# Attention and feed-forward: the two heads of a pair at partitions 0-63 and 64-127 in the second score pass

**Profiler page.** How to read it: one execution, slowest core, us unless ns; L and a number is a source line. 1 busy time by engine, 2 the same in 40 slices (tenths; PEclk the granted TensorE clock), 3 DMA queues, 4 the chain that set the end, 5 groups by cost and what they waited for, 6 DMA issues and landing times.

```text
span 518.5 us, 6374 instructions
## 1 busy us (share of the span) xinstructions
PE 417.6 (81%) x2096; PEld 268.0 (52%) x2096; DVE 335.7 (65%) x930; ACT 283.2 (55%) x529; POOL 127.6 (25%) x146
## 2 busy tenths in 40 slices
PE   1616787899679989997779999997899899889656
PEld 1313353456346756664356656574357656545524
DVE  5796356458975685659966685479845866752423
ACT  3214254437556496638556587457374776486143
POOL 6453000101731122204432303216221304102210
PEclk9956599799989999999989999999799999999858
DMA  7005105010500105200502032302302050100101
GB/s 251 1 10 111 43 1 123 4 53 3 123 3 31 55 13 112 96 3 1 123 1 84 2 81 44 96 2 53 72 1 83 3 124 3 42 3 2 42 0 40
DMA packets 16608, 25.11 MB, mean 48 GB/s; under 512 B 2240, under 2 KB 8768, under 8 KB 16576
## 3 DMA queue, kind: packets, MB, share of 16 engines
q1 hardware_dynamic: 14720, 19.20, 15.2%
q0 software_dynamic: 1040, 3.67, 2.1%
q10 hardware_dynamic: 816, 1.84, 0.9%
HBM read 7.40 MB, written 4.19 MB: 22 GB/s over the span
## 4 chain that ended last, share of the span: by engine, by line
PE 55%; DVE 22%; ACT 14%; DMA 3%; issue 2%; SPq 2%; POOL 0%; POOLq 0%; DVEq 0%; ACTq 0%
PE ps_w L276 8%; PE ps_b L347 7%; PE ps_o L383 5%; PE ps_o L380 4%; ACT e L618 4%; PE ps_a L368 4%; PE ps_w L418 4%; DVE nmax L885 3%; PE ps_w L285 3%; PE ps_w L269 3%; PE ps_w L316 3%; PE ps_w L287 3%; PE ps_w L286 3%; PE ps_w L331 3%; PE ps_a L372 2%
## 5 line engine op out<-in xcount | busy, mean ns | idle before, releaser
L885 DVE TENSOR_REDUCE nmax<-ps_b 128x2 f32<-128x308 f32 x256 | 110.4, 472 | 58.4 <-PE ps_b L347 54.6
L347 PE MATMUL ps_b<-kb,xq 98*128 98x308 f32 x256 | 83.7, 387 | 17.3 <-DVE nmax L885 12.8
L618 ACT ACTIVATE e<-ps_a 128x512 f32<-128x512 f32 x160 | 84.8, 613 | 20.1 <-PE ps_a L372 10.8
L347 PEld LDWEIGHTS ps_b<-kb,xq 98*128 98x128 f32 x256 | 47.2, 197 | 56.3 <-DVE nmax L885 38.1
L368 PE MATMUL ps_a<-xq,kb 102*128 102x512 f32 x128 | 47.4, 452 | 13.9 <-ACT e L618 10.2
L622 ACT ACTIVATE osb<-ps_o 128x512 f32<-128x512 f32 x32 | 19.1, 597 | 51.3 <-PE ps_o L383 51.3
L1084 POOL TENSOR_TENSOR nm<-mv,minus_one 128x4 f32<-128x4 f32 x17 | 3.3, 196 | 168.1 <-DVE mv L803 168.1
L1117 POOL TENSOR_TENSOR qh<-xd,ot 128x1024 fp32r<-128x1024 f32 x7 | 16.5, 2355 | 97.9 <-ACT ot L666 79.2
L901 DVE RECIPROCAL rl<-ps_o 128x16 f32<-128x16 f32 x32 | 8.2, 256 | 46.8 <-PE ps_o L391 46.8
L418 PE MATMUL ps_w<-xk,w 128*128 128x512 f32 x64 | 33.1, 645 | 6.2 <-DVE ql L835 3.2
L368 PEld LDWEIGHTS ps_a<-xq,kb 102*128 102x128 f32 x128 | 23.0, 193 | 28.2 <-ACT e L618 20.3
(11 more groups left out here) (135 smaller groups left out, 888.1 us busy)
## 6 DMA issues: line engine op xcount, KB each, us to landing
xq<-qh SPq DMA_DIRECT2D x64, 128.0 KB, 2.4
x_in<-x SPq DMA_DIRECT2D x9, 512.0 KB, 3.5
xq<-ql SPq DMA_DIRECT2D x32, 128.0 KB, 2.4
out<-rt POOLq DMA_DIRECT2D x7, 512.0 KB, 3.4
w<-weights ACTq DMA_DIRECT2D x1, 1024.0 KB, 9.7
xq<-ct SPq DMA_DIRECT2D x64, 8.0 KB
cx<-context SPq DMA_DIRECT2D x4, 154.0 KB, 3.5
w<-weights ACTq DMA_DIRECT2D x1, 512.0 KB, 5.2
```

The source lines that it names most:

```text
L347: pe.matmul(ps_b[:, u % 2, 0:2 * M].rearrange("p (a m) -> p a m", a=2), xq[0:ROW_MAX, par, g, P * j:P * j + P], kb[0:ROW_MAX, t // 2 % 2, ...
L618: nc.scalar.activation(e[:, n % 10, :], ps_a[:, n % 3, :], ACT.Exp).then_inc(e_ready, 1)
L885: dve.tensor_reduce(nmax[:, u // 2, 2 * (u % 2):2 * (u % 2) + 2], ps_b[:, u % 2, 0:2 * M].rearrange("p (a m) -> p a m", a=2), AX_X, ALU.ma ...
```

**Starting point.**

- time, median of 3 runs: 522.39 us (522.05 to 524.24)
- the profiled execution's own time: 520.33 us
- its span: 518.5 us
- mean granted TensorE clock: 0.932
- busy: PE, PEld, DVE, ACT, POOL: 81%, 52%, 65%, 55%, 25%
- chain that ended last: PE 55%, DVE 22%, ACT 14%, DMA 3%, issue 2%, SPq 2%
- second score pass, the 128 matmuls of single heads (L368): busy 47.4 us
- first score pass (L347): busy 83.7 us
- exponentials (L618): busy 84.8 us

**Task.**

```python
q = (layernorm(x) @ Wq.T).reshape(B, N, H, D).transpose(0, 2, 1, 3)      # B 4, N 1024, H 16, D 16
k = (ctx @ Wk.T).reshape(B, M, H, D).transpose(0, 2, 1, 3)               # M 154
v = (ctx @ Wv.T).reshape(B, M, H, D).transpose(0, 2, 1, 3)
q = _layernorm(q, ln_g, ln_b) * SCALE                                    # over the 16 channels of a head
k = _layernorm(k, ln_g, ln_b)
attn = jax.nn.softmax(jnp.einsum('bhnd,bhmd->bhnm', q, k), axis=-1)
out = jnp.einsum('bhnm,bhmd->bhnd', attn, v)
x = x + out.transpose(0, 2, 1, 3).reshape(B, N, C) @ Wp.T + bp
x = x + ffn(layernorm(x))       # sigmoid(xr @ W_r.T) * (square(relu(xk @ W_k.T)) @ W_v.T)
```

**Modification.** The stack of a pair grows from 102 to 128 rows: the first head's in partitions 0 to 63, the second's in 64 to 127. In the second pass each head is a matmul of its own 64 rows, and the two of a pair are issued one behind the other once both PSUM buffers are free. Both use one set of stacked keys `ka`, and the first pass a masked copy of it, `kb`, made with a per-partition scale `own`. The tile of the remaining 26 keys of four heads (`attend_rest`) uses all 128 rows. Keys of a sequence are transposed in three tiles in place of five. `stack_queries` issues transfers of 16 rows in place of 32. Rows of constants are filled by two transfers at the start, and some weights are loaded into another buffer to make room.

```diff
-ROW_HI, ROW_HI2, ROW_LO, ROW_ONE, ROW_MAX, ROWS = 0, 32, 64, 96, 98, 102
+HALF = P // 2
+ROW_HI, ROW_HI2, ROW_LO, ROW_ONE, ROW_MAX = (0, 80), (16, 96), (32, 112), (60, 66), 62
...
             def stack_queries(t, par):
                 wait(sp, qh_ready, KC * (t + 1))
-                for row, src in ((ROW_HI, qh[:, :, :].bitcast(F32)), (ROW_HI2, qh[:, :, :].bitcast(F32)), (ROW_LO, ql)):
+                for rows, src in ((ROW_HI, qh[:, :, :].bitcast(F32)), (ROW_HI2, qh[:, :, :].bitcast(F32)), (ROW_LO, ql)):
                     if src is ql:
                         wait(sp, ql_ready, KC * (t + 1))
                     for r in range(4):
-                        sp.dma_start(xq[row:row + 32, par, r:G:4, :].bitcast(F32),
-                                     src[32 * r:32 * r + 32, :, :]).then_inc(stacked, 16)
+                        for a, row in enumerate(rows):
+                            sp.dma_start(xq[row:row + D, par, r:G:4, :].bitcast(F32),
+                                         src[32 * r + D * a:32 * r + D * a + D, :, :]).then_inc(stacked, 16)
...
                     pe.matmul(ps_b[:, u % 2, 0:2 * M].rearrange("p (a m) -> p a m", a=2),
-                              xq[0:ROW_MAX, par, g, P * j:P * j + P], kb[0:ROW_MAX, t // 2 % 2, g, :, 0:M],
+                              xq[:, par, g, P * j:P * j + P], kb[:, t // 2 % 2, g, :, 0:M],
                               start=True, stop=True).then_inc(b_ready, 1)
...
-            def attend(t, par, first, last):
...
+            def attend_pair(t, par, gr, i):
+                n, g = 5 * gr + 2 * i, 2 * gr + i
+                pe.wait_ge(max_placed[i], 16 * (GROUPS * t + gr + 1))
+                tile_free(t, n)
+                tile_free(t, n + 1)
+                for a in range(2):
+                    rows_ = slice(HALF * a, HALF * a + HALF)
+                    pe.matmul(ps_a[:, (n + a) % 3, :], ka[rows_, t // 2 % 2, g, :], xq[rows_, par, g, :],
+                              start=True, stop=True).then_inc(a_ready, 1)
+
+            def attend_rest(t, par, gr):
+                n = 5 * gr + 4
+                tile_free(t, n)
+                for g in (2 * gr, 2 * gr + 1):
+                    done = pe.matmul(ps_a[:, n % 3, :], kr[:, t // 2 % 2, g, :], xq[:, par, g, :],
+                                     start=(g == 2 * gr), stop=(g == 2 * gr + 1))
+                done.then_inc(a_ready, 1)
...
+            def keys_stacked(b):
+                wait(act, a_ready, EXPS * (2 * b - 2))
+                for n in range(2):
+                    act.wait_ge(kt_ready, KEY_TILES * b + n + 1)
+                    pairs = ps_w[:, n, :].rearrange("p (g m) -> p g m", m=P)
+                    nc.scalar.activation(ka[:, b % 2, 4 * n:4 * n + 4, :], pairs, ACT.Copy)
+                    for a in range(2):
+                        done = nc.scalar.activation(kb[:, b % 2, 4 * n:4 * n + 4, a, 0:M0], pairs, ACT.Copy,
+                                                    scale=own[:, a:a + 1])
                     done.then_inc(kt_copied, 1)
...
```

More of the change, by code:

```diff
@@ L41 @@
 SLOT = 32
-KPAD = M + 6
-ROW_HI, ROW_HI2, ROW_LO, ROW_ONE, ROW_MAX, ROWS = 0, 32, 64, 96, 98, 102
-WQ, WK, WV, WP, FR, FK, FV = range(7)
+KPAD = M
+HALF = P // 2
+ROW_HI, ROW_HI2, ROW_LO, ROW_ONE, ROW_MAX = (0, 80), (16, 96), (32, 112), (60, 66), 62
+FILL0, FILL1 = 48, 80
+WQ, WK, WV, FR, FK = range(5)
 NW = 7
+HBM_WP, HBM_FR, HBM_FV = 3, 4, 6
 AUX_MU_R, AUX_MU_K, AUX_G, AUX_B, AUX_BP, AUX_ID = 0, 2, 4, 20, 36, 36 + C
@@ L104, in xattn_ffn @@
         kb = sb("kb", [P, 2, G, 2, KPAD], F32R)
+        ka = sb("ka", [P, 2, G, P], F32R)
+        own = sb("own", [P, 2])
         kr = sb("kr", [P, 2, G, P], F32R)
@@ L107, in xattn_ffn @@
         vr = sb("vr", [P, 2, GROUPS, P])
-        ks = sb("ks", [P, G, 2, ROWS])
-        ksr = sb("ksr", [P, GROUPS, ROWS])
+        ks = sb("ks", [P, G, P])
+        ksr = sb("ksr", [P, GROUPS, P])
         kf = sb("kf", [P, 2, C])
@@ L149, in xattn_ffn, with split_source @@
         ps_w = ps("ps_w", [P, 2, T])
+        def split_source(n):
+            return xd[:, n, :].rearrange("p (k c) -> p k c", c=C)
         def sems(text):
@@ L182, in xattn_ffn @@
             "r_ready tanh_ready gate_ready kv2_ready gated out_ready stored xn2_half_ready last_ready last_stored")
-        ZEROED = 14
+        ZEROED = 13
+        STACKED = 16 * 24
         Q_STEPS = 10
         KP_STEPS = 3
+        KEY_TILES = 3
         QH, KH = J * H, 2 * H
@@ L241, in _ @@
                 load_x(t, t)
+            sp.wait_ge(ones_made, 1)
+            for par in range(2):
+                sp.dma_start(xq[FILL0:FILL1, par].bitcast(F32),
+                             osb[0:FILL1 - FILL0, :].unsqueeze(1).broadcast_to([FILL1 - FILL0, G, T])).then_inc(filled, 16)
             sp.dma_start(aux_sb[:, :], aux).then_inc(aux_in, 16)
@@ L320, in keys, with keys_transposed @@
                     reader[ch] = [(v_copied, b + 1)]
[L322 to L327, removed]
+            def keys_transposed(b):
+                pe.wait_ge(ks_ready, b + 1)
+                for n in range(KEY_TILES):
                     free(n % 2)
                     for h in range(4):
-                        source = ks[:, 2 * n + h // 2, h % 2, :] if n < 4 else ksr[:, h, :]
-                        done = pe.transpose(ps_w[0:ROWS, n % 2, P * h:P * h + P], source, ident)
+                        source = ks[:, 4 * n + h, :] if n < 2 else ksr[:, h, :]
+                        done = pe.transpose(ps_w[:, n % 2, P * h:P * h + P], source, ident)
                     done.then_inc(kt_ready, 1)
-                    reader[n % 2] = [(kt_copied, 5 * b + n + 1)]
+                    reader[n % 2] = [(kt_copied, KEY_TILES * b + n + 1)]
             def score_units(t, b, par, gr, first, last):
@@ L340, in score_units @@
                         wait(pe, ct_copied, m)
+                        if m == 0:
+                            pe.wait_ge(filled, 32)
                         if gr == 0:
-                            pe.wait_ge(stacked, 16 * 12 * (t + 1))
-                            pe.wait_ge(kt_copied, 5 * (t // 2 + 1))
+                            pe.wait_ge(stacked, STACKED * (t + 1))
+                            pe.wait_ge(kt_copied, KEY_TILES * (t // 2 + 1))
                     if u >= 2:
@@ L355, in maxima_transposed, with tile_free @@
                 last.then_inc(ct_ready, 1)
-            def attend(t, par, first, last):
[L360 to L374, removed]
+            def tile_free(t, n):
+                wait(pe, e_ready, EXPS * t + ((-1, 0, -2)[n] if n < 3 else n - 2))
+            def attend_pair(t, par, gr, i):
[14 more added lines that the diff above has]
+                done.then_inc(a_ready, 1)
             def weigh_values(t, par, gr):
@@ L439, in one_round @@
                     o_transposed(t - 1)
-                attend(t, par, 0, 3)
+                attend_pair(t, par, 0, 0)
+                attend_pair(t, par, 0, 1)
                 score_units(t, b, par, 1, 2, 3)
-                attend(t, par, 4, 4)
+                attend_rest(t, par, 0)
                 score_units(t, b, par, 1, 4, 5)
@@ L461, in one_round @@
                     queries(t + 1, 0)
-                attend(t, par, 5, 7)
+                attend_pair(t, par, 1, 0)
                 if prepare:
                     queries(t + 1, 1)
+                attend_pair(t, par, 1, 1)
                 score_units(t, b, par, 2, 2, 3)
-                attend(t, par, 8, 9)
+                attend_rest(t, par, 1)
                 score_units(t, b, par, 2, 4, 7)
@@ L476, in one_round @@
                     q_transposed(t + 1)
-                attend(t, par, 10, 13)
+                attend_pair(t, par, 2, 0)
+                attend_pair(t, par, 2, 1)
                 if finish:
@@ L483, in one_round @@
                 score_units(t, b, par, 3, 4, 5)
-                attend(t, par, 14, 14)
+                attend_rest(t, par, 2)
                 score_units(t, b, par, 3, 6, 7)
@@ L491, in one_round @@
                 if prepare and par == 1:
-                    keys_transposed(b, 0, 4)
+                    keys_transposed(b)
                 if finish:
@@ L497, in one_round @@
                     score_units(t + 1, b, 1 - par, 0, 0, 1)
-                attend(t, par, 15, 18)
+                attend_pair(t, par, 3, 0)
+                attend_pair(t, par, 3, 1)
                 if prepare:
                     score_units(t + 1, b, 1 - par, 0, 2, 3)
-                attend(t, par, 19, 19)
+                attend_rest(t, par, 3)
                 if prepare:
@@ L522, in _ @@
             q_transposed(0)
-            keys_transposed(0, 0, 4)
+            keys_transposed(0)
             score_units(0, 0, 0, 0, 0, UNITS - 1)
@@ L583, in keys_copy @@
                 nc.scalar.activation(kt[:, :, :], ps_w[:, :, 0:C], ACT.Square).then_inc(kf_copied, 1)
[L585 to L604, removed]
-                    done.then_inc(kt_copied, 1)
@@ new lines, in keys_stacked @@
```

(62 more changed lines are left out.)

11 lines of the change are left out of this document (5 added, 6 removed).

**Effect.**

| | before | changed |
|---|---|---|
| time, median | 522.45 us (522.05 to 524.24) | 575.12 us (574.08 to 579.21) |
| ratio | | 1.102, interval 1.096 to 1.107 |
| span of the profiled execution | 518.5 us | 573.1 us |
| mean granted TensorE clock | 0.932 | 0.878 |

What follows compares the result with a forecast made beforehand. No engine alone was taken to set the pace (ScalarE does in the second score pass); the SyncE queue adds delay. 522.4 + 19 (four rounds) + 6.7 (start) - 4 (credit) = 544, less about 1: 543 us, range 532 to 551.

Steps and rivals of the forecast that it cites:

- The price of an issue is fixed: SyncE queue: each stacking transfer costs the same issue time whatever its size, so 24 take about 15.5 us instead of 7.8.
- About 4.7 us late in each of four rounds, hidden in rounds with new keys, 6.7 late at the start: Stacking delays group 3's maxima in rounds 0, 2, 4, 6, 19 us together, and the first scores by 6.7 us.
- The slots that the pairs save lie in a wait: Second score pass: the second pair waits for the first exponential to free its buffer, so saved TensorE slots mostly gain nothing.
- A credit of 4 us for kept slots, fewer transposes and fewer copies on VectorE: Groups with other matmuls between heads keep part of a slot; with 8 fewer key transposes and fewer copies, 4 us gained.
- Engines that catch up during the stalls give back about 1 us: During the stalls behind stacking, engines catch up on work, taking about 1 us off the summed 544 us.

**Why the direction was right and the size wrong.**

The measured outcome is 575.1 us against 522.4, 52.7 slower. The main cause is SyncE's queue: with nothing but the stacking transfers cut in two, 24 issues in place of 12 and the same bytes, the kernel before took 548.4 us against 523.8, 24.6 us slower. The rest, 26.7 us (575.1 against 548.4), is what the other parts of the change cost on top of that: the order of matmuls, the copies of keys, the fill of constants and, as far as the traces tell, the pairs. The forecast of 543 us (532 to 551) had credited them with a gain of 4 us.

- **The price of an issue is fixed: right.** 16 rows cost 593 ns where 32 rows cost 598, so stacking holds the queue 15.3 us in place of 7.8. The Trainium skill, "DMA: Bandwidth & Descriptors", Rules for kernel authors, advises to join many small transfers into a large one; the trace agrees: 128 KB and 8 KB hold the queue nearly equally long here, 598 and 578 ns.
- **About 4.7 us late in each of four rounds, hidden in rounds with new keys, 6.7 late at the start: right in the sum, 25.7 against 24.6 us, but by luck, as two errors cancel.** With the transfers alone those four rounds lost 29.8 us, 7.4 each. In round 2 of the changed kernel the next round's first scores, which wait for the stacked queries, come 4.8 late; the forecast had named the pass behind them, which needs the last maxima. The clock granted behind the stall is 0.52, and from the first to the last of these scores it takes 7.0 us in place of 4.8; with TensorE kept busy in the stall, at a clock of 1.0, it took 5.2. Rounds with new keys gave back 5.7 us: GpSimd's split, held up by the late stacking, no longer ran beside VectorE's key stacking (0.22 us in place of 2.31). The start lost 7.1 us.
- **The slots that the pairs save lie in a wait: right, but there is hardly a slot to save.** In group 2 of round 2 the second pair starts 1.56 us behind the first (214.44 to 216.00), when an exponential has freed its buffer. The two matmuls of a pair run side by side (0.49 us for one and for both), yet the pair holds TensorE 0.42 us (262.80 to 263.22) where two single heads of 102 rows, 0.24 us apart, would hold it 0.47; and one 64-row matmul alone, with the old order put back in group 1, held it 0.43. The Trainium skill, "TensorEngine Tiling (Array Packing)", Key Properties, says that a change of tiling mode drains the engine; the trace agrees in so far as one 64-row matmul among taller ones holds it as long as two. The steps to a pair's neighbours are longer too, 0.31 and 0.32 us where these matmuls of queries follow each other at 0.22. So among other matmuls a pair comes to about 0.62 us, an estimate, and is dearer than the two heads that it replaces.
- **A credit of 4 us for kept slots, fewer transposes and fewer copies on VectorE: wrong, and the step that failed.** In place of the gain, the parts besides the transfers cost 26.7 us. What the fewer copies on VectorE gave was not measured alone.
  - *Order in group 1, where a part of a slot should be kept.* The third head now stands behind half of the next round's queries. This order alone, on the kernel before, cost 8.6 us (532.2 against 523.6). In the changed kernel the stretch from group 1's to group 2's maxima took 12.56 us in place of 11.75 in the two rounds where TensorE's granted clock stayed at 1.0, as the third exponential waits, and some 14 in five rounds where the clock fell after the longer idle (1.20 us in place of 0.93).
  - *Keys.* Fewer transposes, but at least three copies by ScalarE of each PSUM tile, and TensorE waits for them: 5.8, 6.8 and 5.8 us from the first transpose to the first scores in the three rounds with new keys, in place of 4.8 or 4.9 in the kernel before with its transfers cut in two. With the second masked copy left out for two of four sequences (and the other two parts mended) it was 4.7 in the two rounds concerned, and the time fell from 563.3 to 560.1 us. The forecast had these copies only as something that eats part of the credit.
  - *The fill, not counted at all.* Two transfers of constants ahead of the small inputs in the queue moved the first matmul from 10.5 to 17.1 us. Issued behind these inputs, the kernel took 569.8 us in place of 575.1.
  - *The pairs.* The stretch from group 0's to group 1's maxima, with two pairs and no change of order, took 12.9 us in the rounds without new keys in place of 12.5, and did so (once 12.6) in every kernel measured with pairs and in none without. That fits the price of a pair; no run takes the pairs alone out.
- **Engines that catch up during the stalls give back about 1 us: mis-sized.** The rounds with new keys gave back 5.7 us, by the collision that fell away, and the stalls themselves cost more than their length, by the clock behind them. Keeping TensorE at work in the stalls held its clock at 1.0 behind the stall of round 2 and shortened the four stages by 7.9 us in all; yet the kernel took 575.9 us, as the time was lost again in other stages (3.2 us of it in group 1, where the clock now fell in seven rounds in place of five).

The parts do not add. With the transfers halved in later rounds the four stages gave back 20.9 us, yet the kernel only 5.7, as the collision of GpSimd and VectorE came back; with the order in group 1 restored that stage lost its excess of 12.6 us, and the kernel 3.4. With the fill, the order and part of the key copies mended it still took 560.1 us, 11.7 above the kernel before with its transfers cut in two; the pairs may account for some 5 us of that (an estimate from the two stretches between groups that no edit touched), and the rest stays open.

**What to carry to other kernels.**

Price a split transfer by issues on its queue, not by bytes, and follow what stands behind it in the queue, at the start too. When matmuls are merged, measure first what a pair holds the engine among its neighbours (here 0.42 us for one or two), and check which neighbours now stand ahead of the result that another engine waits for: a merged pair as written here only starts when the later of its two buffers is free, and everything between moves. A layout that shares data between uses may need more copies per PSUM tile; count these on the engine that copies, where they lie on the path.

**What the runs showed of the hardware.**

- VectorE's subtraction of 26x64 took 2.31 us beside a GpSimd operation of 2.34 us with two operands in SBUF, and 0.22 us when that came later. The Trainium skill, "SBUF — State Buffer", section "SBUF: two separate sides", describes a port pair that one of the two engines holds for a whole instruction; the durations agree with it.
- In round 3 of the changed kernel TensorE's granted clock fell to the 1.2 GHz level (0.50 from 270 to 272 us) behind 1.20 us of idle, and in round 2 it stayed at 1.0, the 2.4 GHz level, behind the same 1.20 us. In the kernel before, with 0.93 us of idle at that place in round 3, it was 1.0 in this stage in each of rounds 0 to 6, and the stage took 11.74 or 11.75 us.
- Two matmuls of 64 rows, one on partitions 0 to 63 and one on 64 to 127, run side by side (0.49 us for one and for both), but one alone among taller matmuls held TensorE as long as the two: 0.43 and 0.42 us.
- A delay in one queue can speed up another stage: 12 more issues a round took 5.7 us off the three stages with new keys.
